# Output weights quantized four weight tiles sooner, h quantized by two engines, the last output block in token order

### Which function is being tuned?

```python
def bit_linear(x, w, b):
    gamma_x = clip(max(abs(x), axis=-1), 1e-05)          # one scale per token
    x_dq = clip(round(x * 127 / gamma_x), -128, 127) * gamma_x / 127
    gamma_w = clip(mean(abs(w)), 1e-05)                  # one scale per matrix
    w_dq = clip(round(w / gamma_w), -1, 1) * gamma_w     # weights of -1, 0, 1
    return x_dq @ w_dq.T + b

x = layernorm(u + attn(u))            # u: 4 x 4096 x 2048
gate = silu(bit_linear(x, gate_w, gate_b))               # 2048 -> 8192
h = gate * bit_linear(x, val_w, val_b)                   # 2048 -> 8192
out = layernorm(x + bit_linear(h, out_w, out_b))         # 8192 -> 2048
```

### Which lines change?

The 64 output weight tiles are quantized over 45 jobs instead of 49, so that the last is due in job 122 instead of 126. SyncE issues the first output weight chunk, then the first four chunks of h and the second weight chunk, at the end of job 126's turn, before it stores the last h tile. VectorE multiplies h by the scales and writes integers; ScalarE copies these to bfloat16 (before: VectorE did both, in two passes). The last of the 16 blocks runs token tile by token tile, 64 matmuls each, and each token tile gets its own eviction, mean, variance, scaling and store.

```diff
@@ -60,7 +60,7 @@
 OW_AT = [[] for _ in range(NJ + 1)]
 for _q in range(NH):
     OW_AT[OWS + _q * 50 // NH].append(_q)
-    OW_AT[OWQ + _q * (NJ - 1 - OWQ) // NH].append(NH + _q)
+    OW_AT[OWQ + _q * (NJ - 5 - OWQ) // NH].append(NH + _q)
 
 C_GXI = 16
 C_MH = 32
...
+        def load_hs(q):
+            if q >= NHS:
+                e.wait_ge(a_hq, q - NHS + 1)
...
@@ -417,53 +456,13 @@
                 load_os(n)
             if j >= NA and JOBS[j][0] == G_ and JOBS[j][1] < 2 * NA:
                 load_sg(JOBS[j][1] - NA)
...
-        def load_hs(q):
-            if q >= NHS:
-                e.wait_ge(v_hq, q - NHS + 1)
...
-        e.wait_ge(v_wq, NJ)
-        for q in range(NHS):
-            load_hs(q)
-        while oq_due < NH // 2:
-            store_oq(oq_due)
-            oq_due += 1
-        e.wait_ge(v_oq, NH)
-        load_ow(0)
-        load_ow(1)
+            if j == NJ - 2:
+                e.wait_ge(v_oq, NH)
+                load_ow(0)
+                e.wait_ge(v_wq, NJ)
+                for q in range(NHS):
+                    load_hs(q)
+                load_ow(1)
         store_h(NH - 1)
         e.wait_ge(p_job, NJ)
         load_ow(2)
@@ -645,6 +644,20 @@
                     e.wait_ge(v_shrow, 2)
                 if d >= 2:
                     e.wait_ge(v_z, 4 * (d - 1))
+                if d == 4 * NG - 1:
+                    for t in range(4):
+                        for kt in range(NH):
+                            q = g * 16 + kt // 4
+                            w = d * 4 + kt // 16
+                            if t == 0 and kt % 16 == 0:
+                                e.wait_ge(d_ow[w % NOW], slot_count(w, NOW))
+                            mm = e.matmul(
+                                ps[:, t * 512:(t + 1) * 512],
+                                hq[q % NHQ][:, kt % 4, t * 128:(t + 1) * 128],
+                                owb[w % NOW][:, kt % 16, :],
+                                start=(kt == 0), stop=(kt == NH - 1))
+                        mm.then_inc(p_lastz, 1)
+                    break
                 for c in range(16):
                     q = g * 16 + c
                     w = d * 4 + c // 4
@@ -657,7 +670,7 @@
                     if c % 4 == 0:
                         e.wait_ge(d_ow[w % NOW], slot_count(w, NOW))
                     if n == 0:
-                        e.wait_ge(v_hq, q + 1)
+                        e.wait_ge(a_hq, q + 1)
                     for k in range(4):
                         kt = c * 4 + k
                         for t in range(4):
@@ -934,27 +947,19 @@
         def scale_h(q):
             g = q // 16
             e.wait_ge(d_hs[q % NHS], slot_count(q, NHS))
-            e.tensor_tensor(hs[q % NHS], hs[q % NHS],
+            e.tensor_tensor(hs[q % NHS].bitcast(I32), hs[q % NHS],
                             shrow[:, g * 512:(g + 1) * 512].unsqueeze(1)
-                            .to_broadcast([128, 4, 512]), ALU.mult)
-
-        def round_h(q):
-            if q > 0:
-                scale_h(q)
-            if q >= NHQ:
-                old = q - NHQ
-                e.wait_ge(p_ch, ((old // 16) * 4 + 3) * 16 + old % 16 + 1)
-            e.drain()
-            e.tensor_scalar(hq[q % NHQ][:, :, :], hs[q % NHS],
-                            MAGIC, MAGIC, ALU.add, ALU.subtract
-                            ).then_inc(v_hq, 1)
+                            .to_broadcast([128, 4, 512]), ALU.mult
+                            ).then_inc(v_hs, 1)
 
         def take_z(g, n):
             d = g * 4 + n
             for t in range(4):
                 s = 4 * g + t
                 zt = zb[s % NZ]
-                if t == 0:
+                if d == 4 * NG - 1:
+                    e.wait_ge(p_lastz, t + 1)
+                elif t == 0:
                     e.wait_ge(p_ch, 16 * (d + 1))
                 if n == 0:
                     e.wait_ge(d_x1[s % NZ], slot_count(s, NZ))
@@ -964,6 +969,20 @@
                     zt[:, n * 512:(n + 1) * 512], ALU.mult, ALU.add,
                     accum_out=zs[:, t * 4 + n:t * 4 + n + 1]
                 ).then_inc(v_z, 1)
+                if d == 4 * NG - 1:
+                    norm_last(t)
+
+        def norm_last(t):
+            nm = col(C_T + 12 + t)
+            zt = zb[(NT - 4 + t) % NZ]
+            e.drain()
+            e.tensor_reduce(nm, zs[:, 4 * t:4 * t + 4], AX.X, ALU.add)
+            e.drain()
+            e.tensor_single_scalar(nm, nm, -INV_D, ALU.mult
+                                   ).then_inc(v_mean, 1)
+            e.wait_ge(a_zs, NT - 4 + t + 1)
+            e.tensor_scalar(zt[:, :], zt[:, :], nm, col(C_T + 20 + t),
+                            ALU.add, ALU.mult).then_inc(v_out, 1)
 
         def norm(g):
             nm = col(C_T + 12, 4)
@@ -991,32 +1010,31 @@
         e.wait_ge(p_shrow, 1)
         take_shrow(0, 4, pset[0][:, 512:2048])
         scale_h(0)
-        e.wait_ge(p_job, NJ)
-        round_h(0)
         take_last(3)
         max_last(2)
         max_last(3)
         for q in range(1, 6):
-            round_h(q)
+            scale_h(q)
         e.wait_ge(p_mt, 2)
         scales(4, NT, pset[1])
         for q in range(6, 11):
-            round_h(q)
+            scale_h(q)
         e.wait_ge(p_shrow, 2)
         take_shrow(4, NT, pset[1])
         for q in range(11, 16):
-            round_h(q)
+            scale_h(q)
         for g in range(NG):
             for n in range(4):
                 if g + 1 < NG:
                     if n == 2:
                         for c in range(4):
-                            round_h((g + 1) * 16 + c)
+                            scale_h((g + 1) * 16 + c)
                     if n == 3:
                         for c in range(4, 16):
-                            round_h((g + 1) * 16 + c)
+                            scale_h((g + 1) * 16 + c)
                 take_z(g, n)
-            norm(g)
+            if g + 1 < NG:
+                norm(g)
 
     def act(e):
         def rstd(out, var):
@@ -1074,6 +1092,16 @@
                 e.wait_ge(v_tho, 1)
             e.activation(os_[n % 2][:, :].bitcast(I32), os_[n % 2][:, :],
                          AF.Identity, scale=col(C_TOI)).then_inc(a_oq, 1)
+
+        def round_h(q):
+            e.wait_ge(v_hs, q + 1)
+            if q == 0:
+                e.wait_ge(p_job, NJ)
+            if q >= NHQ:
+                old = q - NHQ
+                e.wait_ge(p_ch, ((old // 16) * 4 + 3) * 16 + old % 16 + 1)
+            e.activation(hq[q % NHQ][:, :, :], hs[q % NHS].bitcast(I32),
+                         AF.Copy).then_inc(a_hq, 1)
 
         for j in range(3):
             round_w(j)
@@ -1105,6 +1133,8 @@
                         e.wait_ge(v_lasth, n + 1)
                     else:
                         e.wait_ge(v_h, NH)
+                    if n == 3:
+                        round_h(0)
                     t = slice(n * 512, (n + 1) * 512)
                     e.activation(habs[:, t], hb[v % 2][:, t], AF.Abs
                                  ).then_inc(a_lastabs, 1)
@@ -1116,10 +1146,15 @@
                              ).then_inc(a_habs, 1)
                 v += 1
 
+        for q in range(1, 16):
+            round_h(q)
         for g in range(NG):
-            e.wait_ge(v_mean, g + 1)
+            if g + 1 < NG:
+                for c in range(16):
+                    round_h((g + 1) * 16 + c)
             for t in range(4):
                 s = 4 * g + t
+                e.wait_ge(v_mean, g + 1 + (t if g == NG - 1 else 0))
                 var = col(C_T + 16 + t)
                 if s == 0:
                     e.wait_ge(a_abs, NPA)
```

More of the change, by code:

```diff
@@ L253, in build_program @@
     v_hs = sem("v_hs")
-    v_hq = sem("v_hq")
     v_z = sem("v_z")
@@ L268, in build_program @@
     a_oq = sem("a_oq")
+    a_hq = sem("a_hq")
     a_zs = sem("a_zs")
@@ L286, in build_program @@
     p_ch = sem("p_ch")
+    p_lastz = sem("p_lastz")
     def col(i, n=1):
@@ L388, in load_sg, with load_x1, load_ow, store_out @@
             e.dma_start(sg[1][:, :], sg_scr[k, :, :]).then_inc(d_sg, 16)
+        def load_x1(g, t):
+            n = 4 * g + t
+            if n >= NZ:
+                e.wait_ge(st_out[n % NZ], 16 * (n // NZ))
+            e.dma_start(zb[n % NZ][:, :], x1_scr[n, :, :]
+                        ).then_inc(d_x1[n % NZ], 16)
+        def load_hs(q):
+            if q >= NHS:
+                e.wait_ge(a_hq, q - NHS + 1)
+            g, c = q // 16, q % 16
+            if g == 0:
+                done = 1 + max(VORDER.index(i) for i in range(4 * c, 4 * c + 4))
+                for i in range(2):
+                    e.wait_ge(st_h[i], 16 * ((done + 1 - i) // 2))
+            e.dma_start(hs[q % NHS][:, :, :],
+                        h_scr[4 * c:4 * c + 4, :, g * 512:(g + 1) * 512]
+                        .rearrange("k p t -> p k t")
+                        ).then_inc(d_hs[q % NHS], 16)
+        def load_ow(w):
+            if w >= NOW:
+                e.wait_ge(p_ch, 4 * (w - NOW) + 4)
```

(13 more changed lines are left out.)

### What did one profiled run look like?

The page is one execution under the profiler, slowest core; times in us unless marked ns, Lnnn a source line. Parts: engine busy times, 40 slices in busy tenths (PEclk is TensorE's granted clock), DMA queues, the critical chain, the costliest instruction groups (busy, mean ns, idle before and its releaser), DMA issues.

```text
span 3111.1 us, 32949 instructions; the slowest of 8 cores (3091.3 to 3111.1 us)
## 1 busy us (share of the span) xinstructions
PE 2965.2 (95%) x13516; PEld 1389.7 (45%) x13516; DVE 1262.2 (41%) x994; ACT 1115.0 (36%) x870; POOL 72.6 (2%) x20
## 2 busy tenths in 40 slices
PE   7899699997999999999999999999799999999997
PEld 3555344443444444444444444444344444444443
DVE  3344422222354444444555655555803405306201
ACT  3666456664444444444444544444000100100101
POOL 0222100000000000000000000000000000000000
PEclk8777699998999999999999999999899999999998
DMA  7999799997778787787788788784946737628521
GB/s 239 311 326 301 232 298 322 332 333 242 224 247 248 241 261 242 253 260 243 240 277 276 272 284 276 239 261 165 318 140 198 235 116 241 219 95 278 177 72 68
DMA packets 187717, 746.94 MB, mean 240 GB/s; under 512 B 12336, under 2 KB 78192, under 8 KB 115184
## 3 DMA queue, kind: packets, MB, share of 16 engines
q1 hardware_dynamic: 187568, 744.85, 73.6%
HBM read 598.00 MB, written 146.80 MB: 239 GB/s over the span
## 4 chain that ended last, share of the span: by engine, by line
PE 83%; DMA 9%; ACT 2%; DVE 2%; issue 2%; SPq 1%; DVEq 1%; POOL 0%; ACTq 0%; POOLq 0%
PE pA L632 26%; PE pB L632 26%; PE pB L664 14%; PE pA L664 14%; DMA wst<-gw 4%; DMA os<-vw 3%; PE pA L551 1%; PE pA L547 1%; DMA hb<-vw 1%; PE pB L524 1%; ACT wst L1035 1%; DMA wst<-h_scr 0%; DMA os<-ow 0%; DVE cols L728 0%; ACT junk L1051 0%
## 5 line engine op out<-in xcount | busy, mean ns | idle before, releaser
L632 PE MATMUL pA<-X,wq 128*128 128x512 bf16 x4096 | 898.3, 380 | 9.7 <-DVE wq L803 4.9
L632 PE MATMUL pB<-X,wq 128*128 128x512 bf16 x4096 | 896.5, 379 | 0.9 <-DVEq L792 0.7
L632 PEld LDWEIGHTS pA<-X,wq 128*128 128x128 bf16 x4096 | 401.5, 98 | 495.9 <-issue 15.8
L632 PEld LDWEIGHTS pB<-X,wq 128*128 128x128 bf16 x4096 | 400.9, 98 | 485.2 <-issue 3.7
L1128 ACT ACTIVATE junk<-zb,cols 128x2048 bf16<-128x2048 f32 x16 | 32.0, 2002 | 874.3 <-DVE cols L974 873.2
L1062 ACT ACTIVATE wst<-wst,cols 128x2048 int32<-128x2048 f32 x128 | 254.1, 1987 | 17.7 <-DVEq L784 17.7
L1067 ACT ACTIVATE os<-os 128x2048 f32<-128x2048 f32 x64 | 122.3, 1911 | 368.3 <-DMA os<-ow 368.3
L1075 ACT ACTIVATE os<-os,cols 128x2048 int32<-128x2048 f32 x64 | 128.2, 2003 | 326.0 <-DMA os<-ow 325.9
L664 PE MATMUL pA<-os,hq 128*128 128x512 fp8e4 x1024 | 227.9, 385 | 17.5 <-DMA os<-oq_scr 11.6
L937 DVE TENSOR_TENSOR wst<-wst,park 128x2048 f32<-128x2048 f32 x64 | 146.3, 2287 | 205.3 <-DMA wst<-h_scr 204.9
L664 PE MATMUL pA<-owb,hq 128*128 128x512 fp8e4 x1024 | 222.5, 379 | 0.0
(11 more groups left out here) (122 smaller groups left out, 1766.3 us busy)
## 6 DMA issues: line engine op xcount, KB each, us to landing
os<-ow SPq DMA_DIRECT2D x128, 1024.0 KB, 10.8
wst<-gw SPq DMA_DIRECT2D x124, 1024.0 KB, 11.8
wst<-vw SPq DMA_DIRECT2D x64, 1024.0 KB, 7.8
h_scr<-hb SPq DMA_DIRECT2D x64, 1024.0 KB, 12.9
wst<-h_scr SPq DMA_DIRECT2D x64, 1024.0 KB, 12.0
os<-vw SPq DMA_DIRECT2D x32, 1024.0 KB, 16.6
hb<-vw SPq DMA_DIRECT2D x32, 1024.0 KB, 16.7
os<-oq_scr SPq DMA_DIRECT2D x32, 1024.0 KB, 5.9
```

Source lines behind the costliest of these rows:

```text
L632: mm = e.matmul(ps[:, n * 512:(n + 1) * 512], wq[j % NWQ][:, k, :], X[:, k, n * 512:(n + 1) * 512], start=(k == 0), stop=(k == NK - 1))
```

### How long did it take before?

| what | value |
|---|---|
| time, median of 3 runs | 3115.41 us (3113.65 to 3116.44) |
| the profiled execution | 3112.92 us, span of its slowest core 3111.1 us |
| spans of the 8 cores | 3091.3 to 3111.1 us |
| TensorE busy | 2965.2 us, 95% of the span |
| one block of 256 matmuls in the output phase, chain of waits | 55.25 us |
| TensorE busy from 2245 to 3040 us | 795.00 of 795 us, granted clock 1.00 |
| TensorE busy from 2193 to 2245 us | 46.07 of 52 us, granted clock 0.89, DMA share 1.01 |
| VectorE scaling one chunk of h (wst<-wst,park 128x2048) | 2287 ns |
| ScalarE, one pass over 128x2048 into integers (os<-os,cols) | 2003 ns |
| transfer of one chunk of h (wst<-h_scr, 1024 KB) | 12.0 us from issue to landing |

### Did it help?

New time over old: 0.9948, so faster.

The changed kernel takes 3101.49 us (median), the kernel before 3115.41 us. The ratio is 0.9948, with a 95% interval of 0.9929 to 0.9966: 16 us faster by the ratio, between 11 and 22. The forecast was 3094.9 us, a gain of 20.5 us, so about four fifths of it came. In two of the five timed runs of the changed kernel one die ran at a lower clock (3231 and 3482 us); the ratio leaves such runs out.

The account below looks back on a forecast made before the run. TensorE was taken to bound the output phase, so gains come only where it waits: 3115.4 - 10 (passage) - 10.5 (tail) = 3094.9 us. Passage gain up to 13 us; 3117 us on the other side; faster likely at 0.94.

Parts of the forecast that it names:

- the tail: Behind the last matmul: 16.1 us of norm work shrinks to one token tile's, 5.6 us with issue; gain 10.5 us.
- the passage into the output phase: From the last job into the first output block: earlier loads gain 10 us, up to 13 without the half-clock stretch.
- Both other steps: Last block: first three tiles' work hides under 13.8 us of matmuls a tile; last weight chunk, wanted at 10.4 us, lands in about 6.
- The first output matmul: After the last job: weights already landed, TensorE waits only for the first h chunk, starting near 2184.4 us, 7.5 us sooner.
- The middle: First output block: fifth h chunk lands near 2199 us, ready near 2203; VectorE's scale work delays the seventh to about 2213.
- The step that failed: First output block after the seventh h chunk: runs at TensorE's pace with DMA nearly full, keeping the 10 us gain.
- No loss: Job phase: weight work squeezed into 45 jobs raises a DMA share of 0.84 a little, costing no time.
- The strongest way to the other side: Job phase: TensorE waits about 0.5 us for weight tiles in each of 45 jobs, giving 3117 us; no separate chance given.
- the half-clock stretch behind the seventh chunk: First output block: 32 matmuls that took 9.54 us; if this slow stretch goes away, the passage gains up to 13 us.

### Why was the prediction right, and where 4 us went?

The change made the kernel about 16 us faster (ratio 0.9948, interval 0.9929 to 0.9966), where the forecast had 20.5 us: 10.5 for the tail, which came, and 10 for the passage into the output phase, of which 5.6 came. The main cause of the gain is the tail. Behind the last matmul, the last block's layer norm ran four variance passes in a row; handled token tile by token tile, three of the four run under the matmuls that follow. That cut the stretch from the last matmul to the end of the span from 21.3 to 10.8 us, 10.4 of the 15.0 us by which the mean span of the cores fell. The tail's change put alone onto the kernel before cut that stretch to 11.2 us and left the steady blocks at 828.6 us. The rest is the passage (from the start of the last job matmul to the second output block), 79.6 to 74.0 us; with the passage changed alone it was 73.5 us, and the tail 21.3 us again.

Point by point:

- The tail was forecast to gain 10.5 us, from durations of 0.75, 0.6, 2.0, 0.8 and 1.35 us with issue for the one token tile that is left, and gained 10.4 us. Both other steps held: that one token tile's norm would hide under the 13.8 us of matmuls of the next, and that the last weight chunk would land in time though it is wanted 10.4 us into the block. From the start of the second block to the last matmul it takes 828.6 us before and after.

- The first output matmul was forecast 7.5 us sooner, at 2184.4 us: the weights would be there, and only the scaling of the first chunk of h and ScalarE's copy of it would be waited for. On the slowest core it came at 2185.25 us, as the mean of the cores 4.2 us sooner. Two terms were off. The forecast took a gap of 11.6 us from the slowest core, where the mean of the eight is 10.3 us from matmul to matmul (12.0 on that core). And ScalarE's copy of the first chunk started at 2183.20, though its input was ready at 2181.57 (2179.28 + 2.29): ahead of it in ScalarE's program stands the wait for the last piece of h, 1.6 us that the forecast had at nothing. With both passes on VectorE the gap is 3.8 us, not 6.1.

- The middle was right almost to the microsecond: the fifth chunk was to land near 2199 and VectorE's scale work to hold the seventh until about 2213; on the slowest core VectorE took up the fifth at 2199.12 and TensorE the seventh at 2213.05. As the mean of the cores the ninth chunk starts 9.0 us sooner after the last job.

- The step that failed is the next one: that from there the block would run at TensorE's pace, so that the 10 us would be kept. From the ninth chunk to the second block it went from 29.6 to 33.0 us: 3.4 of the 9.0 us were given back. The forecast had "DMA nearly full" in the same sentence and drew nothing from it. TensorE got ahead, the transfers didn't get faster: on every core TensorE stopped for 1.6 to 3.1 us ahead of the fifteenth chunk of h. The windows view, two stretches of the kernel before and then two of the changed kernel (length, busy time of PE, PEld, DVE, ACT and POOL, granted clock, DMA share, GB/s):

```profile
2150.00:2180.00 30.00, 30.00 (x145) 14.03 (x142) 19.72 (x23) 9.72 (x7) 0.00 (x0) 1.00 0.44 152
2180.00:2261.00 81.00, 63.45 (x281) 28.78 (x280) 63.18 (x44) 0.63 (x1) 0.00 (x0) 0.87 1.01 320
```

```profile
2150.00:2180.00 30.00, 29.41 (x138) 13.74 (x139) 18.15 (x21) 5.89 (x5) 0.00 (x0) 1.00 0.77 244
2180.00:2255.00 75.00, 63.76 (x280) 28.91 (x281) 43.35 (x28) 31.09 (x17) 0.00 (x0) 0.91 0.95 303
```

  Ahead of the end of the last job the DMA share rose from 0.44 to 0.77: that is what the earlier issue bought. Behind it both kernels move 303 to 320 GB/s, at shares of 0.95 to 1.01.

- That queued bytes were the limit is shown by moving them. The four loads of x1 (the output of the first layer norm, which is added to the output blocks; 4 MB, needed by VectorE only at the end of the first block) stand between the last chunks of h. With them behind the last chunk of h, the late waits for h vanished, and 3.4 to 6.3 us of waiting came up ahead of the second block, whose weight chunk was now behind x1: passage 75.2 us, and 2.1 us more lost in the second block. With the same loads behind that weight chunk as well, all of it vanished: 70.0 us, 28.9 us from the ninth chunk to the second block on every core, nothing lost later, and the median load of h landed 9.7 us after its issue instead of 12.8 (each on the slowest core). So with x1 out of the way the passage gains 9.6 us, close to the forecast 10. The whole time doesn't resolve these 4 us: the ratio to the kernel before was 0.988, with an interval of 0.9799 to 0.9962 that overlaps the changed kernel's.

- The Trainium skill, DMA: Bandwidth & Descriptors, section Queues, rings and completion order, says that within a ring descriptors are taken up in the order in which they were put there. The trace agrees: weights issued at 2236.14 us behind x1 released TensorE at 2255.28 us, where the same chunk issued ahead of x1 cost TensorE no wait.

- Which part of the passage carries its gain is only in part shown. With the weight quantization, and with it the loads, as late as before, the passage took 83.0 us, longer than the 79.6 us before any change (80.7 us on the second chip, on which this was measured), although the first matmul still came after 6.5 us. Nothing in that run speaks for the order of the issues alone. But it also put the last weight store behind the loads, and SyncE waited 8.4 us for it to land; how much of the loss is the later time and how much this store stays open. With the work on h put back on VectorE alone the first matmul came 2.3 us sooner, on every core, and the rest of the passage took 3.7 us longer; the sum, about 1.5 us, was measured on another chip than the changed kernel and is no more than small.

- No loss was forecast for quantizing the output weights in 45 jobs instead of 49, and none was seen. The 128 jobs took 1802.7 us before and 1801.1 us changed, and the DMA share from 1475 us to the last job was 0.77 in both (the forecast had 0.84). On a second chip two kernels with the 49-job schedule took 1809.0 and 1808.8 us, two with the 45-job one 1804.7 and 1808.0 us. The strongest way to the other side, 0.5 us a job, would have been 22 us.

- The forecast left open whether the half-clock stretch behind the seventh chunk (32 matmuls in 9.54 us instead of 7.07) would go away. On the slowest core it shrank to 8.75 us, with a granted clock of 0.58 in its first 3.4 us; four of the eight cores have it, as before. Behind the 5.69 us wait the first matmuls ran at the 1.2 GHz level again (granted clock 0.50 from 2185.3 to 2189 us), and on five cores another such stretch came behind the wait late in the block.

### What carries over to other kernels?

Where two phases meet, list the transfers in the order in which they are issued beside the order in which the engine that sets the pace wants them; a load that nobody on that path wants yet costs it time if it is issued ahead. Getting the engine started sooner is worth no more than the bytes in front of its last operand allow, so a DMA share near 1 over the stretch, as here, has to be entered as a term, not as a remark. At the end of a kernel, count what stands behind the last matmul and change the loop order of the last block alone, so that all but the last piece of it runs under matmuls.

### What was not expected of the hardware?

32 matmuls of 128x512 that take 7.07 us took 8.75 us behind short waits: behind 2.43 and 2.75 us of waiting in the changed kernel. Behind a wait of 2.04 us, in the kernel with the x1 loads behind the last chunk of h, the 32 matmuls took 7.07 us. The wait of 2.75 us so cost TensorE 4.4 us. The length of the wait alone doesn't decide it: on core 4 of the kernel before, 32 matmuls behind a wait of 3.90 us took 7.12 us, and on core 5 of the kernel with the x1 loads behind the weight chunks as well, 32 behind 2.00 us took 8.75 us. The mean granted clock of 2180 to 2255 us was 0.91 in the changed kernel and 0.58 in the 3.4 us behind the wait of 2.43 us.

ScalarE's copy from integers to bfloat16 took 1910 ns each time (1909 to 1912), also between passes of another function (the absolute values of h), and brought no pause behind it: copy at 2183.20 us, the absolute values at 2185.01. The Trainium skill, ScalarE: Activation LUTs, section Table sets: the hidden batching unit, says that cheap functions such as copy and abs are in every table set; the missing pause is in line with that.
